# Transposed down products, smaller expert blocks, and norms by token halves in a two-layer MoE and attention kernel

## What was changed

In the first layer the down products take the weights as the stationary operand (two tiles of 128 output channels) and the activations of all places move; the sums come out with channels on the partitions. ScalarE copies them out, TensorE transposes them back into PSUM, and ScalarE then scales them by the gates as before. The places of the first layer go from 320 to 288, those of the second from 384 to 352, its crowded pass from 256 to 128. Both layer norms work by halves of 512 tokens. The token rows are stored by halves, and the gates in a store of their own. Gathers and scatters move only the rows in use in the last tile. The attention string is another, and the norm of the second layer's first half has pieces in it.

```diff
-    L0 = Moe("l0", w1_d.shape[2], True, 5 * P // 2)
-    L1 = Moe("l1", v1_d.shape[1] // E, False, 3 * P, 2 * P)
+    L0 = Moe("l0", w1_d.shape[2], True, 9 * P // 4)
+    L1 = Moe("l1", v1_d.shape[1] // E, False, 11 * P // 4, P)
...
# attention_order: the string differs throughout, and
+    for after, piece in ((("out", GROUPS - 1, NH - 1), ("mean", 0)), (("turn", NH - 1, KC - 1), ("norm", 0))):
+        order.insert(order.index(after) + 1, piece)
...
# SyncE
-            sp.wait_ge(rows_copied, TT // 2)
-            sp.dma_start(rows_d.rearrange("(t p) c -> p t c", p=P), rows[:, :, :]
+            sp.dma_start(rows_d.rearrange("(t p) c -> p t c", p=P)[:, :, C:ROW], rows[:, :, C:ROW]
                          ).then_inc(moe_sems[m.name]["rows_out"], 16)
+        def store_tokens(m, rows_d, th):
+            sp.dma_start(rows_d[th * HALF:(th + 1) * HALF, 0:C].rearrange("(t p) c -> p t c", p=P),
+                         rows[:, QT * th:QT * (th + 1), 0:C]).then_inc(moe_sems[m.name]["rows_out"], 16)
...
# TensorE
+        def down_sums(m, n, f, par, wait_lo):
+            cols = m.ups * P
+            for k in range(KC):
+                c = slice(cols + k * P, cols + (k + 1) * P)
+                for i, w in enumerate((w_lo, w_hi)):
+                    pe.matmul(bank[4 + k][:, 0:n], w[:, f, c], a_hi[:, par, 0:n], start=f == 0 and i == 0, stop=False)
+            wait_lo()
+            for k in range(KC):
+                mm = pe.matmul(bank[4 + k][:, 0:n], w_hi[:, f, cols + k * P:cols + (k + 1) * P], a_lo[:, par, 0:n],
+                               start=False, stop=f == m.nf - 1)
+            return mm
...
+            def turn_sums(e, located):
+                pe.wait_ge(s["y_out"], KC * (e + 1))
+                pe.wait_ge(s["gy_ready"], e + 1)
+                pe.wait_ge(s["from_ready"], located)
+                for t, n in m.tiles:
+                    for k in range(KC):
+                        mm = pe.transpose(y_turned(t)[0:n, k * P:(k + 1) * P],
+                                          y_sum[:, k, t * P:t * P + n], ident[:, :])
+                mm.then_inc(s["y_turned"], 1)
...
+                    if m.gated and e and f == 1:
+                        turn_sums(e - 1, located)
                     down(e, f)
...
-        turn_rows(1)
+        for th in range(NH):
+            turn_rows(1, th)
...
-        logits(router_w)
+        for th in range(NH):
+            pe.wait_ge(xnT_ready, 1 + KC * (th + 1))
+            logits(router_w, th)
...
# ScalarE
+            def sums_out(e):
+                act.wait_ge(s["a_free"], (e + 2) * m.nf)
+                if e:
+                    act.wait_ge(s["y_turned"], e)
+                for k in range(KC):
+                    act.activation(y_sum[:, k, :], bank[4 + k][:, 0:m.nb], ACT.Copy).then_inc(s["y_out"], 1)
...
+                    if f == 1 and m.gated and not first:
+                        gated_outputs(e - 1, 1 - par)
                     if f == 0:
-                        if not first:
+                        if not first and m.gated:
+                            sums_out(e - 1)
+                        elif not first:
                             gated_outputs(e - 1, 1 - par)
...
# VectorE: layer_norm(i) becomes token_stats(tt), token_means(i, th), norm_rows(i, th)
+        def norm_rows(i, th):
+            half = slice(QT * th, QT * (th + 1))
+            dve.wait_ge(ln_std, NH * i + th + 1)
+            link(dve.reciprocal(rstd[:, half], std[:, half]))
+            for tt in range(QT * th, QT * (th + 1)):
                 dve.tensor_scalar(rows[:, tt, 0:C], tok[:, tt, :], tok_mv[:, tt, 0:1], rstd[:, tt:tt + 1],
                                   ALU.subtract, ALU.mult).then_inc(normed, 1)
```

More of the change, by code:

```diff
@@ L89 @@
 STREAMS = (
[L90 to L95, removed]
+    "XXXXXRRRRFRRRRRFRRRRRRFRFFRRRMRRRRPRRXCRRRCRRRCRRCRCCRCCRFRRCCRPRRXPCFRRFRPRCRFRFVCRFRCCFRVRCMRRVRRV"
+    "RTORRRCRFCRRCRCCRCRCVCMCRRFRRCRCRCVCRRCCRVRCFRRCCCRRCRCRCCRVCRCRCRRCCRVCRRCCRCRVRCCRRCCRVCCRCCXMVCVC"
+    "CVCCCRRTRCRFRCFRCRCVCROCCRFCFRRRCCRVRCFCRRCVCRRFMRFCRVRCCRRCVRCCRRRCCVRCCRCRRCCCCRCRVRCRCCVCRRRCCRVC"
+    "CCRRRRRVTCCCRRCCCCRRVTCOCCMCRRRVRFRRVRRVRFFOFTCCFCRRRCRRCFCRCORCCVCRRMCRCRVCRRRCCVRCRCRRCRCCRFCRRCCC"
+    "RVCRCRCVCRRCCRFCRVCRCRRCRCRCVCRVCFRRCCFCCRRVTCCVCCMCCVVFOTFOCCCOCCOCCFVCCOCCOCCOCCCVCCCVCCVOCCCVCCCF"
+    "CCCFCCVVVFTFFOOOOOOO"
 )
@@ L125, in attention_order @@
     assert not any(streams.values())
+    for after, piece in ((("out", GROUPS - 1, NH - 1), ("mean", 0)), (("turn", NH - 1, KC - 1), ("norm", 0))):
+        at = order.index(after) + 1
+        assert at > order.index(("wo", QT - 1))
+        order.insert(at, piece)
     return order
@@ L327, in build, with y_turned, turned_bank @@
     maxcol_ready, pv_done, taken_out, biased = sem("maxcol_ready"), sem("pv_done"), sem("taken_out"), sem("biased")
+    def y_turned(t):
+        return bank[6][:, t * C:(t + 1) * C] if t < 2 else bank[7][:, C:2 * C]
+    def turned_bank(i, th, k):
+        return bank[2 * k + th] if i == 0 else bank[k + RING * (th == 0)]
     def staging(m, b):
@@ L512, in _ @@
                     load_stage(sp, L1, 0, b)
-        sp.wait_ge(by_vector, len(BY_VECTOR))
-        sp.dma_start(res1_d[0:T, :].rearrange("(t p) c -> p t c", p=P), tok[:, :, :]).then_inc(s1["res_in"], 16)
-        store_rows(L1, rows1_d)
+        for th in range(NH):
+            sp.wait_ge(by_vector, BY_VECTOR["wo", QT * (th + 1) - 1] + 1)
+            sp.dma_start(res1_d[th * HALF:(th + 1) * HALF, :].rearrange("(t p) c -> p t c", p=P),
+                         tok[:, QT * th:QT * (th + 1), :]).then_inc(s1["res_in"], 16)
+            sp.wait_ge(normed, TT + QT * (th + 1))
+            store_tokens(L1, rows1_d, th)
+        store_gates(L1, rows1_d)
         for e in range(1, E):
@@ L584, in gather @@
             pool.sem_inc(dma_go, 1)
-            for t, _ in m.tiles_of(e):
-                pool.indirect_dma_start(got[:, par, t, :], None, rows_d,
-                                        bass.IndirectOffsetOnAxis(from_row[:, par, t:t + 1], 0)
+            for t, n in m.tiles_of(e):
+                pool.indirect_dma_start(got[0:n, par, t, :], None, rows_d,
+                                        bass.IndirectOffsetOnAxis(from_row[0:n, par, t:t + 1], 0)
                                         ).then_inc(s[f"gathered{par}"], 16)
@@ L596, in further @@
             pool.sem_inc(dma_go, 1)
-            for t in range(NT):
-                pool.indirect_dma_start(got_o[:, t, :], None, rows_d,
-                                        bass.IndirectOffsetOnAxis(from_row_o[:, t:t + 1], 0)
+            for t, n in m.tiles:
+                pool.indirect_dma_start(got_o[0:n, t, :], None, rows_d,
+                                        bass.IndirectOffsetOnAxis(from_row_o[0:n, t:t + 1], 0)
                                         ).then_inc(s["o_gathered"], 16)
@@ L603, in further @@
             pool.sem_inc(dma_go, 1)
-            for t in range(NT):
-                pool.indirect_dma_start(res_d, bass.IndirectOffsetOnAxis(to_row_o[:, t:t + 1], 0),
-                                        gated_o[:, t, :], None, compute_op=ALU.add
+            for t, n in m.tiles:
+                pool.indirect_dma_start(res_d, bass.IndirectOffsetOnAxis(to_row_o[0:n, t:t + 1], 0),
+                                        gated_o[0:n, t, :], None, compute_op=ALU.add
                                         ).then_inc(s["o_added"], 16)
@@ L629, in expert @@
                 pool.sem_inc(dma_go, 1)
-                for t, _ in m.tiles_of(e):
-                    pool.indirect_dma_start(res_d, bass.IndirectOffsetOnAxis(to_row[:, par, t:t + 1], 0),
-                                            gated_y[:, par, t, :], None, compute_op=ALU.add
+                for t, n in m.tiles_of(e):
+                    pool.indirect_dma_start(res_d, bass.IndirectOffsetOnAxis(to_row[0:n, par, t:t + 1], 0),
+                                            gated_y[0:n, par, t, :], None, compute_op=ALU.add
                                             ).then_inc(s["added"], 16)
-            pool.wait_ge(s["rows_out"], 16)
-            pool.wait_ge(s["res_in"], 32)
+            pool.wait_ge(s["rows_out"], 16 * (NH + 1))
+            pool.wait_ge(s["res_in"], 32 if m.gated else 16 * (NH + 1))
             if m.gated:
@@ L697, in three, with logits @@
             return last
-        def logits(weights):
-            for tt in range(TT):
+        def logits(weights, th):
+            for tt in range(QT * th, QT * (th + 1)):
                 for k in range(KC):
@@ L703, in logits @@
                                    weights[:, k, :], start=k == 0, stop=k == KC - 1)
-            mm.then_inc(logits_done, 1)
+            if th == NH - 1:
+                mm.then_inc(logits_done, 1)
         def rank(i):
@@ L716, in rank, with find @@
             mm.then_inc(ranked, 1)
-        def find(out, one_hot, tiles=NT):
-            for t in range(tiles):
```

(116 more changed lines are left out.)

39 lines of the change are left out of this document (20 added, 19 removed).

## The computation

```python
# x: 1024 tokens (32 x 32) of 256 channels, all float32
def moe0(x):                      # 8 experts, hidden size 1024, two best per token
    ew = top2_gates(softmax(x @ gate_w))
    y = einsum('esf,efh->esh', silu(x @ w1[e]) * (x @ w3[e]), w2)
    return sum_e(y * ew)
def attention(x):                 # causal, 16 heads of 16 channels
    q, k, v = split(x @ Wqkv + bqkv)
    return softmax(mask(q @ k.T / 16)) @ v @ Wo + bo
def moe1(x):                      # 8 experts, hidden size 512, two best per token
    return sum_e(gate_e * (gelu(x @ w1[e]) @ w2[e]))
x = x + moe0(group_norm(x))
t = x + attention(layer_norm(x))
t = t + moe1(layer_norm(t))
```

## Baseline

| | before |
|---|---|
| median of 3 runs | 601.49 us (599.21 to 602.1) |
| profiled execution, own time | 603.44 us |
| its span in the profile | 601.8 us |
| PE (matmul) busy | 502.0 us, 83% |
| DVE busy | 412.5 us, 69% |
| ACT busy | 281.1 us, 47% |
| POOL busy | 203.0 us, 34% |
| mean granted TensorE clock | 0.94 |

### Its profile

How to read it: one execution, slowest core, us unless ns; L and a number is a source line. 1 busy time by engine, 2 the same in 40 slices (tenths; PEclk the granted TensorE clock), 3 DMA queues, 4 the chain that set the end, 5 groups by cost and what they waited for, 6 DMA issues and landing times.

```text
span 601.8 us, 10508 instructions
## 1 busy us (share of the span) xinstructions
PE 502.0 (83%) x3520; PEld 408.8 (68%) x3533; DVE 412.5 (69%) x1225; ACT 281.1 (47%) x663; POOL 203.0 (34%) x229
## 2 busy tenths in 40 slices
PE   0729999999999999339899989899987259799992
PEld 0729999999999999238545555455455259798882
DVE  3757788887887775175998767678235647777651
ACT  2413544445444452132336656466753036576771
POOL 6041053250522303457110541402110034757745
PEclk9999999999999999859998999899998559899997
DMA  8663365573645602224340310500002325656754
GB/s 314 193 188 133 106 160 143 164 203 125 158 134 169 192 8 27 31 74 104 80 126 4 61 48 2 109 3 2 2 0 71 107 67 137 153 130 169 170 122 47
DMA packets 48445, 63.73 MB, mean 106 GB/s; under 512 B 6832, under 2 KB 36080, under 8 KB 48368
## 3 DMA queue, kind: packets, MB, share of 16 engines
q1 hardware_dynamic: 37184, 47.02, 25.1%
q0 software_dynamic: 11200, 15.94, 14.7%
HBM read 45.84 MB, written 11.60 MB: 95 GB/s over the span
## 4 chain that ended last, share of the span: by engine, by line
PE 64%; DVE 16%; DMA 7%; ACT 4%; issue 4%; SPq 2%; POOL 2%; POOLq 0%; ACTq 0%; DVEq 0%
PE banks L696 23%; PE banks L745 10%; PE banks L981 6%; PE banks L960 5%; PE banks L1000 5%; PE banks L749 5%; PE banks L729 2%; SPq L398 2%; DVE w_lo L1303 2%; DMA got<-rows,from_row 2%; PE banks L702 2%; DVE banks L1555 2%; DVE hot L1295 2%; ACT gated_y L1112 2%; PE banks L1028 1%
## 5 line engine op out<-in xcount | busy, mean ns | idle before, releaser
L1303 DVE TENSOR_TENSOR w_lo<-stage,w_hi 128x512 fp32r<-128x512 f32 (+1 forms) x200 | 90.7, 504 | 20.3 <-ACT w_hi L1056 19.6
L696 PE MATMUL banks<-xg_hi,w_hi 128*128 128x320 f32 (+2 forms) x328 | 82.3, 333 | 4.4 <-DVE xg_lo L1433 2.2
L631 POOL DMA_INDIRECT res<-gated_y,to_row x24 | 37.9, 1579 | 138.0 <-ACT gated_y L1112 114.5
L1056 ACT ACTIVATE w_hi<-stage 128x512 fp32r<-128x512 f32 (+1 forms) x200 | 83.6, 485 | 0.6 <-DMA stage<-in_w 0.6
L586 POOL DMA_INDIRECT got<-rows,from_row x50 | 52.3, 1046 | 89.9 <-DMA rows<-rows 56.4
L745 PE MATMUL banks<-w_hi,a_hi 128*128 128x256 f32 (+1 forms) x296 | 78.6, 295 | 3.0 <-DVE a_hi L1403 1.8
L1178 ACT ACTIVATE probs<-banks 128x512 f32<-128x512 f32 (+3 forms) x128 | 57.9, 506 | 43.1 <-PE banks L981 42.2
L696 PE MATMUL banks<-xg_lo,w_hi 128*128 128x320 f32 (+2 forms) x328 | 77.7, 319 | 0.0
L696 PE MATMUL banks<-xg_hi,w_lo 128*128 128x320 f32 (+2 forms) x328 | 77.7, 318 | 0.0
L960 PE MATMUL banks<-k_st,q_st 128*128 128x512 f32 (+2 forms) x192 | 68.5, 400 | 7.0 <-DMA q_st<-qk_lo 3.7
L745 PE MATMUL banks<-w_lo,a_hi 128*128 128x256 f32 (+1 forms) x296 | 74.1, 280 | 0.0
(11 more groups left out here) (194 smaller groups left out, 820.5 us busy)
## 6 DMA issues: line engine op xcount, KB each, us to landing
stage<-in_w SPq DMA_DIRECT2D x48, 512.0 KB, 5.7
stage<-in_ffn_w SPq DMA_DIRECT2D x36, 256.0 KB, 3.8
rows<-rows SPq DMA_DIRECT2D x2, 1056.0 KB, 5.4
q_st<-qk_hi SPq DMA_DIRECT2D x12, 128.0 KB
k_st<-qk_hi POOLq DMA_DIRECT2D x18, 64.0 KB, 3.8
xT<-in_xT SPq DMA_DIRECT2D x2, 512.0 KB, 4.1
tok<-res SPq DMA_DIRECT2D x2, 512.0 KB, 4.4
out<-tok SPq DMA_DIRECT2D x1, 1024.0 KB, 4.4
```

The costliest lines, as they stand in the source:

```text
L631: pool.indirect_dma_start(res_d, bass.IndirectOffsetOnAxis(to_row[:, par, t:t + 1], 0), gated_y[:, par, t, :], None, compute_op=ALU.add).t ...
L696: last = pe.matmul(out, w, x, start=start and i == 0, stop=stop and i == len(terms) - 1)
L1056: ins = act.activation(dst, src, ACT.Copy)
L1303: ins = dve.tensor_tensor(lo, src, f32(hi), ALU.subtract)
```

## Expected

TensorE was taken to bound the first layer. Terms: 601.5 - 21 + 1.5 (tail) - 5.5 (second layer) - 4 (normalizing, logits) - 1 (gates) - 2 (first norm) = 569.5 us; with hidden waits 571, range 560 to 583.

## Timing with the edit

Faster: a run takes 4.5% less time than it did.

| | before | after |
|---|---|---|
| median of 4 runs | 601.2 us (599.21 to 602.1) | 574.4 us (573.48 to 574.57) |
| ratio after/before | | 0.955, 95% interval 0.952 to 0.9581 |
| profiled execution, own time | 603.44 us | 574.41 us |
| its span | 601.8 us | 572.5 us |
| PE busy | 502.0 us | 477.9 us |

The forecast was 571 us with a range of 560 to 583. Both traces, cut at the same events, give the stages. "To last scatter" is the start of the first layer's last scatter DMA, "values" the end of the last product with v.

What follows compares the result with a forecast made beforehand.

Steps and rivals of the forecast that it cites:

- The main cause: First layer: TensorE bounds it; six down matmuls of 288 columns and shorter up matmuls save 2.6 us per expert, 21 in eight.
- The cost of a matmul: First layer: a 288-column matmul takes about 130 ns, interpolated between 256 and 320 columns; 0.45 us less per chunk.
- One step about the first layer: Expert's start, first layer: VectorE's blocks of weight splits and one-hots will hold TensorE more often; no separate size given.
- The longer tail: Last expert of the first layer: its longer tail gives back 1.5 us.
- The first norm by halves: First norm, between first layer and attention: saves about 2 us.
- Between attention and the second layer: Normalizing and router logits stand in series; first half ahead saves about 4 us, gates stored apart 1 us.
- Storing the gates apart: Before the second layer's gather: helps little, 1 us, as the gather also needs the one-hots.
- The second layer: 352 columns save 2.5 us over 32 chunks; crowded pass with half the places and one scatter fewer about 3 more.
- The attention string: Attention: the new string counted as zero, uncertain by 4 us.
- The start: Start to first up product of the first layer: forecast change 0.
- The other side: Either layer's smaller places overflow, an unpipelined further block of some 45 us runs, about 616 us; slower 0.07.

## Review

### Why the prediction was right, and where it was not

**The main cause: the first layer's experts, bound by TensorE, stream fewer columns.** The forecast was that the six down matmuls of 288 columns in place of nine of 256, with up products of 288 in place of 320 columns, save 2.6 us per expert and 21 us in eight. In the trace a chunk went from 2.80 to 2.40 us and a steady expert from 25.3 to 22.68 us, 2.6 us. With both parts undone in the first layer (down products in their old form, 320 places) the kernel took 597.5 us instead of 574.4: 23 of the 27 us. Either part undone alone took 587.0 us (old down products) or 589.2 us (320 places), so neither makes the gain by itself. Together they give less than the 27.4 us that the two single losses add up to, because fewer places shorten the down matmuls only in the new form: 32 places are worth 1.9 us per expert with it and 1.3 without.

**The cost of a matmul was read from its neighbours in size, and held.** The estimate was 130 ns for 288 columns, between about 115 ns for 256 and 147 ns for 320; measured were 133 ns, so the chunk saved 0.40 us and not 0.45.

**One step about the first layer was wrong: that VectorE's weight splits and one-hots would now hold TensorE more often at an expert's start.** They hold it as long as before. Summed over a steady expert, the matmuls of the chunks took 1.1 us beyond their full pace before and 1.1 us after, and 1.2 us with the old down products at 288 places. The chain changed all the same: before, it ran through ScalarE's gated evictions, its weight split, VectorE's split, activations and one-hots; in the changed kernel it is TensorE's alone, and ScalarE starts its weight split 0.80 us behind the start of the token search instead of 1.28, as it evicts two sums (0.71 us) there instead of three gated tiles (1.18 us). But with both parts undone the split starts 1.29 us behind it, the chain is TensorE's alone too, and a steady expert takes 25.25 us, as before. The 2.6 us came out right because the errors balance, which is luck: the matmuls saved 3.3 us of the forecast 3.6, the transposes of the sums cost 0.6 instead of 0.8, the token search took 0.15 us longer, which the prediction had not counted, and VectorE took back nothing where 0.2 us had been left for it.

**The longer tail held.** Forecast was 1.5 us more; from the start of the last chunk's down products to the first scatter it took 3.3 us before (244.51 to 247.83) and 4.7 us after (223.23 to 227.96).

**The first norm by halves: forecast 2 us gained, the stage was 0.4 us longer.** VectorE's normalizing now starts while GpSimd clears two buffers, and the first normalizing instruction took 2.89 us instead of 0.41. Before, the start fell later within those memsets, and the longest such instruction took 1.36 us. With GpSimd's second pair of memsets held back the stage fell from 17.4 to 15.0 us, 2 us less than the 17.0 us of before. That is the forecast number, but up to 1 us of it may be the memset and not the halves: in the kernel before, that one instruction took 1.36 us where the others took 0.40, and that kernel was not run with its memsets held back. The step that failed was to count VectorE's order of work only, and not what runs beside it on GpSimd. The Trainium skill, "SBUF — State Buffer", section "Who interferes with whom", says that VectorE in a two-port mode, which tensor_scalar can enter, and GpSimd share a port pair, and that whoever comes second is blocked for the whole instruction. This trace agrees: the 2.89 us ended within 0.2 us of the second memset's end, and the instruction was kept out until then from the last microsecond of the first.

**Between attention and the second layer: forecast 5 us, measured 4.8.** From the last values to the gates being written it took 27.7 us before and 23.3 after, where normalizing and logits by halves were forecast to save 4. No run undid the halves; six more traces that have them show 22.1 to 24.8 us there, 2.8 to 5.6 us less than before. Storing the gates apart was forecast at 1 us and gave nothing here: from the gates to the first gather it took 6.47 us before and 6.53 after. The gather no longer waits for a 5.33 us store, which is worth 0.3 us (6.17 us in the run with 384 places in the second layer), but with 352 places the token search took 1.22 us instead of 0.80 and ate it. The remaining 0.4 us of the stage lie behind the gather.

**The second layer: mis-sized or not, the runs leave it between 3 and 5 us where 5.5 was forecast.** With the old places put back, the second layer took 112.6 us in the trace against 107.5 to 110.4 us in six traces with the new ones, and the kernel's median rose by 5.2 us. A steady expert went from 10.84 to 10.61 us, 0.23 us where the matmul count gives four times 0.08. Over eight experts that is 1.8 us of the 2.5 forecast; the crowded pass of half the places and the scatter left out, forecast at 3 us, are then worth between 1 and 3.

**The attention string was counted as zero, give or take 4 us, and that is not refuted.** The stage was 3.1 us shorter in the changed kernel's trace, but with the old string put back it took 174.8 us, and with the new one 174.4 to 177.0 us in six traces. The median with the old string was 577.3 us, 3 us more, and its trace is of the fastest execution, so a gain of up to 3 us stays open.

**The start was forecast unchanged and gained 1.4 us.** With 288 places in the first layer the first up product started at 42.8 to 43.0 us, with 320 places at 43.8, so about 1 us of it comes from the places. The total is therefore close in part by luck: this and the 3.1 us of attention, both forecast at zero, stand against what the first norm and the second layer fell short.

**The other side did not come.** The prediction put a further block at some 45 us if an expert overflowed its smaller places; no run had one, so that figure stays unmeasured. The first layer's stage shrank by 18.4 us and nothing ran between its last expert and attention.

### What to carry to other kernels

Which operand stays and which moves decides how many columns stream: with 288 tokens and 256 outputs, three tiles of tokens cost three passes of 256 columns, two tiles of outputs two passes of 288. That choice and the number of places work on each other, so price them together, from the durations of neighbouring sizes. Do not price a wait by the fact that the chain goes through it: here the chain left ScalarE and VectorE, and TensorE lost the same 1.1 us per expert as before. Sum the busy engine's own time from start to start instead. And before moving VectorE's work earlier, look at what GpSimd is doing at the new time.

### What the runs showed of the hardware that was not expected

- A normalizing instruction of 0.41 us took 2.89 us beside two GpSimd memsets issued back to back (3.50 and 1.80 us), so it was kept out through the end of one and the whole of the next (it ended 0.2 us behind it). With the memsets later, all four took 1.38 us together.
- Every first layer starts at the lower of the clock's two levels, for a time that differs between executions: up products of 288 columns follow each other at 240 ns instead of 133, those of 320 at 267 instead of 147. Counted from the first up product, the clock rose after 7.9 us in the changed kernel (42.8 to 50.7 us, granted clock 0.50), with TensorE working nearly without a break, after 4.3 us in the kernel before and after 9.4 and 9.5 us with the old down products at 288 and 320 places. In another execution of the changed first layer it rose after 2.9 us, and the stage took 187.4 us instead of 188.9.
- In the kernel before, the granted clock reads 1.00 from 44 to 50 us, but the trace has no clock record ahead of 48.5 us, and the pace of the matmuls (start us, us, of two matmuls each) shows the lower level until then. The mean of 0.94 counts that stretch as full clock.

```profile
46.53 0.73 PE L696 MATMUL banks<-xg_lo,w_hi 128*128 128x320 f32 x2
47.06 0.73 PE L696 MATMUL banks<-xg_hi,w_lo 128*128 128x320 f32 x2
...
49.38 0.46 PE L696 MATMUL banks<-xg_hi,w_hi 128*128 128x320 f32 x2
49.67 0.46 PE L696 MATMUL banks<-xg_lo,w_hi 128*128 128x320 f32 x2
```

- Variants of this kernel spread by up to 8 us from run to run (old down products: 581.1 to 589.2 us) while the changed kernel's four runs lay within 1.1 us. Parts worth 2 or 3 us could be placed only by stage times in the traces.
